# Two more weight-product units ahead of the next tile's projection, and the first weight loaded in two halves

### What is the reference?

```python
x1_rep = relu(einsum('bld,hd->blh', layernorm(x), W))
x2_rep = relu(einsum('bld,hd->blh', ctx, W))
alpha = softmax(einsum('bih,bjh->bij', x1_rep * diagonal, x2_rep) + mask)
x = x + einsum('bij,bjd->bid', alpha, ctx)
h = layernorm(x)
y1 = _ln(h + _mha(h, in_proj_w, ...), ln1_g, ln1_b)      # 4 heads over the 2 batches
y2 = _ln(y1 + _moe(y1, wg, w1, b1, w2, b2), ln2_g, ln2_b) # top 1 of 8, 256 rows each
x = x + y2
# in _moe there is no nonlinearity between the two products of an expert:
h = einsum('ecd,edf->ecf', disp, w1) + b1
y = einsum('ecf,efd->ecd', h, w2) + b2
```

### Which lines change?

Of the 12 units of each of the stages 1 to 7, gap 0 takes 6 instead of 4, and gap 1 takes 4 instead of 6 (in stages 3 and 7: 2 instead of 4). The totals of each stage, and stages 0, 8 and 9, stay. The weight wx is loaded in two halves, the first by SyncE's queue as before, the second by ScalarE's queue, where the context and the other loads of that queue come behind it; the first product waits for both halves.

```diff
-UNITS = [(0, 0, 0), (4, 6, 2), (4, 6, 2), (4, 4, 4), (4, 6, 2), (4, 6, 2), (4, 6, 2), (4, 4, 4), (4, 8, 4), (8, 4, 16)]
+UNITS = [(0, 0, 0), (6, 4, 2), (6, 4, 2), (6, 2, 4), (6, 4, 2), (6, 4, 2), (6, 4, 2), (6, 2, 4), (4, 8, 4), (8, 4, 16)]
...
         @block.sync
         def _(sp):
-            sp.dma_start(wx_sb[:, :, :], wx).then_inc(s_wx, 16)
+            sp.dma_start(wx_sb[:, 0, :], wx[:, 0, :]).then_inc(s_wx, 16)
...
         @block.scalar
         def _(act):
+            act.dma_start(wx_sb[:, 1, :], wx[:, 1, :]).then_inc(s_wx, 16)
             act.dma_start(ctxT[:, :, :], ctx_fm).then_inc(s_ctx, 16)
...
             pe.wait_ge(s_c256, 1)
-            pe.wait_ge(s_wx, 16)
+            pe.wait_ge(s_wx, 32)
```

### Where does the old version spend its time?

One profiled execution on the slowest core, in us unless ns is written; L12 is line 12 of the kernel. 1 busy time (PEld: TensorE's weight loads), 2 busy tenths in 40 slices (PEclk: granted clock), 3 DMA queues, 4 the chain that ended last, 5 costly groups with the idle time before them and its releaser, 6 DMA issues.

```text
span 210.6 us, 3301 instructions
## 1 busy us (share of the span) xinstructions
PE 191.2 (91%) x1026; PEld 145.4 (69%) x1026; DVE 151.8 (72%) x504; ACT 67.6 (32%) x179; POOL 111.0 (53%) x153
## 2 busy tenths in 40 slices
PE   6999999999999999999999999889999979999500
PEld 2768788687777877867786786676787767778300
DVE  0547265988798798899979879979748204699970
ACT  2123212341523241442143245123231162566440
POOL 2345135313757565578277547557462750467673
PEclk9999999999999999999999999999999999999975
DMA  6999999983714824002292185290375189712211
GB/s 187 284 366 429 293 378 418 395 301 92 311 40 107 325 84 150 3 0 100 50 353 100 50 277 195 103 364 37 124 227 228 49 256 360 284 37 92 81 36 52
DMA packets 12153, 40.10 MB, mean 190 GB/s; under 512 B 1901, under 2 KB 5249, under 8 KB 10824
## 3 DMA queue, kind: packets, MB, share of 16 engines
q1 hardware_dynamic: 9520, 34.41, 46.0%
q0 software_dynamic: 2096, 5.05, 6.6%
q10 hardware_dynamic: 520, 0.44, 0.7%
HBM read 28.62 MB, written 12.62 MB: 196 GB/s over the span
## 4 chain that ended last, share of the span: by engine, by line
issue 27%; POOL 24%; PE 23%; DVE 12%; DMA 8%; ACT 2%; POOLq 1%; SPq 0%; DVEq 0%
DMA slot_rows<-disp,slot 5%; PE psW L936 4%; POOL zw L295 4%; POOL hb L269 3%; PE psTB L850 3%; POOL x_sb L299 3%; POOL slot_rows L314 3%; POOL disp L263 3%; POOL rstd_b L259 2%; POOL rstd_y L259 2%; DMA wx_sb<-in_wx 2%; PE psKV L906 2%; DMA arena<-slot_rows 2%; POOL nmb L290 1%; DVE stats_z L774 1%
## 5 line engine op out<-in xcount | busy, mean ns | idle before, releaser
L936 PE MATMUL psW<-ring 128*128 128x256 f32 x256 | 60.3, 381 | 0.0
L936 PEld LDWEIGHTS psW<-ring 128*128 128x128 f32 x256 | 47.6, 190 | 6.7 <-issue 0.9
L314 POOL DMA_INDIRECT slot_rows<-disp,slot x16 | 16.2, 1015 | 12.7 <-issue 5.1
L384 POOL DMA_INDIRECT out_x<-disp,arena x16 | 16.5, 1029 | 6.9 <-issue 5.7
L263 POOL TENSOR_TENSOR disp<-xres,rows 128x512 f32<-128x512 f32 x8 | 10.3, 1286 | 16.6 <-DVE o_sb L597 16.6
L850 PE MATMUL psTB<-arena,wc 128*128 128x256 f32 x64 | 15.6, 386 | 1.2 <-DVE xres L559 1.2
L913 PE MATMUL psP<-wo_sb,oT 128*128 128x264 f32 x64 | 16.0, 393 | 0.0
L906 PE MATMUL psKV<-win_sb,hd 128*128 128x512 f32 x32 | 15.1, 593 | 0.0
L913 PEld LDWEIGHTS psP<-wo_sb,oT 128*128 128x128 f32 x64 | 11.7, 190 | 3.2 <-issue 1.3
L850 PEld LDWEIGHTS psTB<-arena,wc 128*128 128x128 f32 x64 | 11.6, 190 | 3.2 <-issue 1.9
L404 ACT ACTIVATE x1T<-psTB 128x512 f32<-128x512 f32 x8 | 4.8, 597 | 27.2 <-PE psTB L850 27.2
(11 more groups left out here) (172 smaller groups left out, 421.7 us busy)
## 6 DMA issues: line engine op xcount, KB each, us to landing
ring<-in_w12in SPq DMA_DIRECT2D x8, 2048.0 KB, 9.0
slot_rows<-disp SPq DMA_DIRECT2D x8, 514.0 KB, 7.5
arena<-slot_rows SPq DMA_DIRECT2D x7, 514.0 KB, 7.6
out_x<-x_sb SPq DMA_DIRECT2D x8, 256.0 KB, 4.0
arena<-in_x_fm SPq DMA_DIRECT2D x1, 1024.0 KB, 9.3
x_sb<-in_x_tok SPq DMA_DIRECT2D x1, 1024.0 KB, 11.4
win_sb<-in_win SPq DMA_DIRECT2D x1, 640.0 KB, 7.1
rows<-in_rows SPq DMA_DIRECT2D x1, 640.0 KB, 8.3
```

What stands on the lines that cost most here:

```text
L314: pool.indirect_dma_start(out=xdisp, out_offset=bass.IndirectOffsetOnAxis(ap=slot[:, l, j:j + 1], axis=0), in_=disp[:, l * NJ + j, :], in_ ...
L384: pool.indirect_dma_start(out=out_rows, out_offset=bass.IndirectOffsetOnAxis(ap=slots_i[:, e, s, TOK:TOK + 1], axis=0), in_=zo[:, c:c + D] ...
L936: mm = pe.matmul(AC[:, c * D:(c + 1) * D], ring[:, e % 2, 0, t, c * P:(c + 1) * P], ring[:, e % 2, 1, t, :], start=(t == 0), stop=(t == 7))
```

### How fast was the old version?

| | before |
|---|---|
| median of 3 runs | 211.97 us (211.38 to 212.06) |
| profiled execution: its time / its span | 212.31 us / 210.6 us |
| busy: TensorE matmul (PE), weight load (PEld) | 191.2 us (91%), 145.4 us (69%) |
| busy: VectorE (DVE), ScalarE (ACT), GpSimd (POOL) | 151.8 us (72%), 67.6 us (32%), 111.0 us (53%) |
| mean granted clock of TensorE | 0.981 of full speed |

### What was predicted before the run?

A loop over VectorE, TensorE and ScalarE was taken to set the repeated stages' time; 0.9 + 0.75 + 0.65 + 0.45 - 0.45 + 0.55 - 0.25 = +2.6 us gave 214.6 us, range 213.0 to 216.0.

### What happened to the run time?

New time over old: 1.0233, so slower.

| | before | changed |
|---|---|---|
| median | 212.01 us (6 runs, 211.38 to 212.54) | 217.03 us (6 runs, 216.31 to 217.48) |
| ratio | | 1.0233, 95% interval 1.0206 to 1.0260 |
| profiled execution, time / span | 212.31 / 210.6 us | 217.26 / 215.5 us |
| PE busy | 191.2 us (91%) | 192.6 us (89%) |

The changed kernel is 5.0 us slower; 2.6 us slower was forecast, with 216.0 us as the upper end.

What follows compares the result with a forecast made beforehand.

Steps and rivals of the forecast that it cites:

- o_sb late by the two units: Stages 1, 3, 4: x1T, th and o_sb come about 0.5 us later; estimated +0.9, +0.65 and +0.45 us.
- copy inside gap 0: Stages 2 and 6: units five and six wait for ScalarE's copy, 0.60 us after the products; +0.75 and +0.55 us.
- wait for xres spared: Stage 5: TensorE does not wait for o_sb, so the stage gains its xres wait back, about -0.45 us.
- split load: Head: splitting the 3.53 us weight transfer on the path, with the context issued behind it, gives -0.25 us.
- a later o_sb costs nothing there: Where b12 sums stand between, TensorE does not wait for o_sb; the idle before its transposes is issue.

### Why was the prediction right in its direction and wrong in its size?

The forecast was +2.6 us, and +5.0 us were measured. The main cause of the outcome is the new dealing of the units: with it alone the stages summed to 127.28 us against 122.70 before, and with the load split alone to 122.74 (a stage runs from its transposes of h_sb to those of the next). It works in two ways. The first goes through ScalarE's order: two more units ahead of the next tile's x1 products make ScalarE's relu of them late; the tanh, behind the relu in ScalarE's queue, makes o_sb, VectorE's result of the attention, late; TensorE transposes and projects o_sb, and that result starts VectorE's next stage. With the tanh put ahead of the relu, the new dealing cost 1.31 us instead of 4.57. The second is a pause of TensorE in stages 2 and 6, where the fifth unit of gap 0 must wait for ScalarE's copy of the finished weight bank (0.78 us each).

Both were in the forecast and in the traces. What failed is the size of some terms, by stage (us):

| | forecast | measured |
|---|---|---|
| stages 1, 3, 4: o_sb late by the two units | +0.9, +0.65, +0.45 | +0.84, +0.44, +0.35 |
| stage 2, stage 6: copy inside gap 0 | +0.75, +0.55 | +1.53, +1.25 |
| stage 5: wait for xres spared | -0.45 | -0.13 |
| stage 7: no term | 0 | +0.29 |
| split load | -0.25 | none seen (ratio 0.9996, 0.9963 to 1.0028) |

- **Stages 1, 3 and 4** were read rightly, a little too high: a stage where TensorE already idles for o_sb pays for what delays o_sb.
- **Stages 2 and 6 are the step that failed.** The forecast counted the copy as a pause of TensorE alone and took it that a later o_sb costs nothing there, as the transposes of o_sb have time in hand. Stage 2 of the kernel before, from its first transposes on:

```profile
35.59 0.60 PE L875 MATMUL psTA<-cst,h_sb 128*128 128x128 f32 x4
...
46.30 0.60 ACT L404 ACTIVATE x1T<-psTB 128x512 f32<-128x512 f32 x1 [0.76 <-PE psTB L850]
...
48.03 0.69 DVE L597 TENSOR_TENSOR o_sb<-pv,v1c 128x512 f32<-128x512 f32 x1
...
50.22 0.42 DVE L665 TENSOR_TENSOR b12p<-psP,b12p 128x256 f32<-128x256 f32 x1
...
51.22 2.02 PE L913 MATMUL psP<-wo_sb,oT 128*128 128x264 f32 x8
```

In the changed kernel x1T starts 12.57 us after the stage's first transposes (49.63 - 37.06) instead of 10.71 (46.30 - 35.59), 1.86 us later, and o_sb with it. The transposes of o_sb start only 1.00 us later, and the out products behind them 1.53 us later. With the tanh put ahead of the relu, the transposes start at the same point of stage 2 (15.19 us into it) and wait for o_sb no more, but the out products start 0.54 us sooner:

```profile
35.58 0.60 PE L876 MATMUL psTA<-cst,h_sb 128*128 128x128 f32 x4
...
50.77 0.66 PE L876 MATMUL psTA<-cst,o_sb 128*128 128x128 f32 x4
50.97 0.42 DVE L666 TENSOR_TENSOR b12p<-psP,b12p 128x256 f32<-128x256 f32 x1 [0.92 <-PE psP L951]
...
52.20 2.02 PE L914 MATMUL psP<-wo_sb,oT 128*128 128x264 f32 x8
```

So the pause with the refilling behind it costs about 1.0 us (forecast 0.75), and the other half microsecond is a wait that the forecast had at nothing: the out products wait for VectorE's b12 add, which stands behind o_sb in VectorE's queue. Before, that add ended 0.58 us ahead of the out products (50.22 + 0.42 against 51.22); now they wait 0.45 us for it. Stage 6 shows the same: transposes 0.73 us later, out products 1.25. The forecast had looked at the slack of one wait on o_sb, not at the next consumer of the same queue. One of the five router operations in that queue, on a tile of 128x2, takes 1.02 us in both kernels and ends 0.03 us after GpSimd's addition of 128x512 (53.43 after 53.40 in stage 2 of the changed kernel), which starts on o_sb too. With stages 2 and 6 dealt as before, the sum of the stages fell by 2.73 us (127.27 - 124.54: 1.53 in stage 2, 0.89 in stage 6, 0.32 in stage 7), and the kernel took 214.20 us.

- **Stage 5** spared its wait for xres of 0.50 us, as forecast, and paid 0.43 us for the same b12 add.
- **Stage 7** has no x1 products. There hd, VectorE's difference of the two batches, took 1.10 us instead of 0.77, because hb, GpSimd's addition of a bias, started 0.83 us into the stage instead of 0.49:

```profile
124.63 1.27 POOL L269 TENSOR_TENSOR hb<-h_sb,bo 128x512 f32<-128x512 f32 x1
125.41 0.77 DVE L575 TENSOR_TENSOR hd<-hT 128x256 f32<-128x256 f32 x1 [0.36 <-ACT hT L396]
```

```profile
129.88 1.26 POOL L269 TENSOR_TENSOR hb<-h_sb,bo 128x512 f32<-128x512 f32 x1
130.32 1.10 DVE L576 TENSOR_TENSOR hd<-hT 128x256 f32<-128x256 f32 x1 [0.36 <-ACT hT L397]
```

In stage 7 of all eight traces hd ended 0.28 to 0.29 us after hb did (125.90 and 126.18 before, 131.14 and 131.42 in the changed kernel). The Trainium skill says on its page "SBUF — State Buffer", section "SBUF: two separate sides", that GpSimd and VectorE share a port pair, and that between a GpSimd instruction that reads SBUF and a VectorE instruction with two inputs in SBUF, as hb and hd are, the one that starts first holds the pair to its end while the other is blocked; the traces agree, with those 0.28 us. With stages 2 and 6 dealt as before hd took 0.78 us there and the stage 16.42; that the loss comes from hd is read from these times, and no run moved hb alone.
- **The split load** did land earlier (its halves 3.0 and 2.6 us after issue instead of 3.5), and the wx products started at 3.78 to 3.96 us instead of 4.18 to 4.46 in the traces. Yet the start of stage 1 ranged from 17.57 to 18.68 us in the five traces with the split and from 17.77 to 18.19 in the three without it. The four products took 1.12 to 2.04 us with it and 1.22 to 1.71 without: one product took 0.38 us in one trace and 0.63 in another, while the granted clock reads 1.00 in the windows of both. In two of the five traces with the split, the weight loads of the next products also waited 0.43 and 0.41 us for the context, whose transfer stands behind the second half; without it none did. The Trainium skill, page "TensorE: Matmul & The Clock Gate", section "What you observe", says that the first products of a sustained run are slow and that the moment they speed up shifts by some 0.5 us from run to run. The traces agree in the slow first products, but the moment lies further apart here: with the split alone the wx products started 0.22 us apart from 4.18 us on, and in the changed kernel the last of them, at 5.38 us, still started 0.43 us after the one before. No run isolated what sets it. No trace or run shows the term of -0.25 us, but the interval of the times does not exclude it either.

The two causes overlap and do not add up. Dealing stages 2 and 6 as before gives 2.73 us with the relu first and 1.34 us with the tanh first (0.98 in stage 2, 0.36 in stage 6). What settles it is the run with both causes gone and five stages still on the new dealing: 121.72 us, against 121.75 us in the old dealing with the tanh first. Stage 6 takes 0.57 us more there, and stage 5 0.48 less. The traces show where the 0.57 us arise: hb starts 0.82 us into stage 6 instead of 0.27, hd takes 1.11 us instead of 0.55, and the x1 products start 0.57 us later. So what stage 5 wins by the spared wait for xres is lost again in stage 6; that the later hb follows from the shorter stage 5 is likely by these times but not shown.

### What carries over to other kernels?

Filler work that is moved ahead of a step on an engine that is busy 91% of the time is not free: follow the step's result through the queues of the engines behind it, in order, and look for what stands behind it there though it needs nothing of it, as the tanh behind the relu. When a delay is said to be absorbed, check every consumer of the delayed queue, not only the first; here the transposes of o_sb had about a microsecond in hand, but the out products behind them, which wait for a later operation of the same VectorE queue, only 0.58 us. And count where a group of units ends: a change of the dealing that puts the hand-over of a PSUM bank inside a gap exposes the copy that the next step used to hide (0.78 us of waiting for a copy of 0.60 us).

### What did the runs show of the hardware that had not been expected?

- The same four matmuls at the head took from 1.12 to 2.04 us in eight traces, at a granted clock that reads 1.00; a gain of half a microsecond there can't be read from one profile.
- A VectorE subtraction of 128x256 (hd, in stage 7) took 0.49 to 1.11 us, by how long GpSimd's addition of 128x512 was still running: it ended 0.28 to 0.29 us after GpSimd's in each of the eight traces. In stage 2, with no such addition beside it, it took 0.42 us.
- A VectorE operation on a tile of only 128x2 took 1.02 us and ended 0.03 us after a GpSimd addition of 128x512 that had started before it, in the kernel before and in the changed one.
